# Attention and FFN layer with adapters: three stage borders and one semaphore threshold changed

## Chip, cores and metric

One core of a Trainium2 chip runs the whole program. The metric is the device time of one execution in microseconds, the median over runs.

## What is computed

The input x is 8 sequences of 128 tokens with 512 features. Cut to what matters, the reference is:

```python
c = einsum('bsi,boi->bso', x, cond_weight[ids_a])            # a 512x512 weight per sequence
q, k, v = c @ wq.T, c @ wk.T, c @ wv.T                       # 32 query heads, 8 key heads, 16 wide
a = softmax(causal(rope(q) @ rope(k).T / 4)) @ v             # for 128 tokens all chunks are allowed
x = x + a @ wo.T
y = einsum('bti,oi->bto', x, W) + b + 2 * (x @ A[ids_b]) @ B[ids_b]      # "cond2"
g, u = [y @ deq(Wq).T + 0.02 * (y @ A1 @ B1) for gate, up]   # 1376 wide, int32 levels, step 0.005
h = silu(g) * u
out = x + h @ deq(Wd).T + 0.02 * (h @ A2 @ B2)
```

## The kernel before, in words

The eight sequences are worked in two halves (`i` = 0, 1) of four sequences ("batches", `b` = 0 to 3); a half has 512 tokens, held feature-major as tiles of 128 features by 512 tokens. Precision is kept by splitting an fp32 operand in a rounded part ("hi", written by ScalarE) and a remainder ("lo", written by GpSimd or VectorE). `split3` (L877) makes each product of three matmuls: hi·hi, hi·lo, lo·hi. All five engines run hand-written programs, one block each, joined by counting semaphores; every engine keeps the order in which its block is written, so a wait holds everything behind it.

The stages of a half, with the places that the change touches:

- Adapter matmuls and projections of q, k and v, then rope. SyncE packs q and k through DMAs (L293 to L305).
- Attention. For each batch TensorE computes scores (`scores`, L944), VectorE takes maxima (L716), TensorE transposes them, VectorE writes `shift` (L727), and SyncE sends it by two small DMAs into a row of `q4` (`load_shift`, L316). TensorE's `scores_turned` (L971) of a batch waits for these rows, ScalarE takes exponentials (L488), GpSimd masks them (L626, semaphore `s_p`), and TensorE multiplies them with the values (`values`, L986, bank 0) and with ones (`sums`, L1001, bank 1). VectorE takes reciprocals of the sums (L736). The numerators of the first three batches are copied by ScalarE (L470) and normalised by GpSimd (L609, L613); those of the last are normalised by VectorE in four pieces (`j`, L780), split by ScalarE (L495) and GpSimd (L634). Before the last batch ends GpSimd does `normalise(2)` and `attention_lo(2)` (L629, L630).
- Output projection `wo`: after ten bf16 matmuls on a constant tile (`keep_warm`, L1064) that keep TensorE's clock up, four input tiles j times four output tiles o times `split3`: 48 matmuls, j outermost. `s_wo` is raised for each o in the last j. VectorE adds the residual (L786), ScalarE rounds (L507, `x1` hi), GpSimd makes the remainder (L642, `x1` lo).
- cond2: four input tiles k times four output tiles times `split3`. Its weights `w2` (stored over the last third of `q4`) come from a raw copy in `stage`, loaded by `load_w2` (L324, 1 MB) once all `scores_turned` are done; ScalarE rounds them (L502) and GpSimd makes the remainder (L638, four times 128x512), both after the last batch. 32 small adapter matmuls (L1083) stand before k = 3, and eight matmuls of the adapter's second factor (L1093, L1094) end the stage and raise `s_c2` per o. In half 0 ScalarE and VectorE also convert resident tables here (`resident_hi`, `resident_lo`).
- The gate's low-rank part (L1103, L1104), called "the gate" below, then gate and up projections in 11 steps (L1117 to L1122) and `hidden` (L828: two VectorE operations L832 and L836 on tiles in SBUF), with hi and lo by L534 and L646.
- Down projection in six chunks of weights, m = 11 to 16, c = 0 to 5. Chunk m is converted from integers by VectorE and ScalarE (`convert`, L822 and L512) into `wf[m % 2]` after `wait_convert` (L154), which waits on `s_dn` for the matmuls that read the buffer last. TensorE raises `s_dn` five times in a half (L1151, not for the last chunk); the threshold counts six per half. Chunk 16 holds one half tile. At the end VectorE adds the low-rank part and residual (L864, four times) and scales the result (L869, four times), and SyncE stores it.

Queues: all weight loads, the packing DMAs and the shift rows are issued by SyncE on one hardware queue, in program order. In half 0 SyncE issues two tables (gB 704 KB and dB 256 KB, L343) ahead of `load_shift(1)`.

## Time and profile before

| | us |
|---|---|
| median of 3 runs (lowest, highest) | 402.25 (400.89, 404.22) |
| the profiled execution, its own time | 405.43 |
| its span, first to last instruction | 402.6 |
| outside the span (405.43 - 402.6) | 2.8 |
| mean granted clock of TensorE | 0.961 |

The span is what the rows below divide. The profiled execution is 3.2 us above the median of the three runs, so differences are taken inside the span and then set against the median. Times in rows are microseconds from the span's start; "idle before" in brackets names the engine that ended a wait. Starts of consecutive matmuls of one kind are 0.227 us apart at the full clock; the duration of one (0.39 us) contains its pipeline.

### The profile page before, as it was taken

The page shows a single profiled execution, that of the slowest core. Times are in us where ns is not written, and L with a number is a line of the kernel's source. Part 1 is how long each engine was busy: PE and PEld are TensorE (multiplying, and loading weights), DVE is VectorE, ACT ScalarE, POOL GpSimd, SP SyncE. Part 2 cuts the span into 40 slices and gives each one's busy share as a digit, 9 for nine tenths or more (in the row PEclk, how much of TensorE's full clock was granted, in tenths as well). Part 3 has the DMA queues.
Part 4 walks back from the last instruction along what each step waited for, and adds up shares of the span by engine and source line. Part 5 has one row for each costly group of instructions (what it writes and reads, how often), then busy time and mean ns, then how long its engine had stood idle before and what let it go on. Part 6 is the DMA issues. An engine that isn't in the chain of part 4 may idle for free.

```text
span 402.6 us, 5121 instructions
## 1 busy us (share of the span) xinstructions
PE 370.1 (92%) x1856; PEld 260.0 (65%) x1856; DVE 235.7 (59%) x361; ACT 157.5 (39%) x274; POOL 155.4 (39%) x154
## 2 busy tenths in 40 slices
PE   6999987889989999999999997988899999999893
PEld 2988432223777888887899853422287788888682
DVE  0068685844635579995422777583531548999315
ACT  1256144442633267673002322445331326676200
POOL 6035953566760013324033372457765001424200
PEclk9899989988989999999999998896999999999999
DMA  7953731003213634345084272000502043433002
GB/s 224 409 184 129 264 88 69 3 1 106 87 55 126 241 104 147 115 131 211 0 240 180 78 285 70 15 2 3 209 22 84 0 156 118 145 112 124 0 0 105
DMA packets 21130, 46.72 MB, mean 116 GB/s; under 512 B 2674, under 2 KB 8690, under 8 KB 19826
## 3 DMA queue, kind: packets, MB, share of 16 engines
q1 hardware_dynamic: 18514, 45.28, 32.0%
q10 hardware_dynamic: 2592, 1.13, 1.1%
q8 instruction: 14, 0.23, 0.2%
q14 instruction: 10, 0.08, 0.1%
HBM read 36.31 MB, written 2.10 MB: 95 GB/s over the span
## 4 chain that ended last, share of the span: by engine, by line
PE 72%; DVE 9%; DMA 5%; POOL 5%; issue 3%; ACT 2%; SPq 2%; ACTq 1%; DVEq 0%; POOLq 0%
PE bank L1118 10%; PE bank L1117 10%; PE bank L879 6%; PE bank L880 5%; PE bank L881 5%; PE bank L1147 4%; PE bank L1148 4%; PE bank L1006 4%; PE bank L910 4%; DVE nrm L736 3%; PE bank L996 3%; DMA bias<-in_c_b_dram 3%; PE bank L1122 2%; PE bank L886 2%; PE bank L956 2%
## 5 line engine op out<-in xcount | busy, mean ns | idle before, releaser
L1117 PE MATMUL bank<-arena,wf 128*128 128x512 f32 x176 | 68.5, 389 | 0.0
L1118 PE MATMUL bank<-arena,wf 128*128 128x512 f32 x176 | 68.5, 389 | 0.0
L626 POOL TENSOR_SCALAR_AFFINE_SELECT slots<-slots 128x512 f32<-128x512 f32 x64 | 38.8, 635 | 41.2 <-ACT slots L488 41.1
L488 ACT ACTIVATE slots<-bank 128x512 f32<-128x512 f32 x64 | 33.7, 603 | 47.1 <-PE bank L983 47.0
L716 DVE TENSOR_REDUCE mx<-bank 128x4 f32<-128x512 f32 x64 | 41.0, 682 | 17.2 <-PE bank L960 16.6
L517 ACT ACTIVATE wf<-stage 128x512 fp32r<-128x512 int32 x32 | 20.1, 634 | 57.7 <-PE bank L1122 40.4
L646 POOL TENSOR_TENSOR xc<-slots,xc 128x512 fp32r<-128x512 f32 x8 | 11.0, 1375 | 78.7 <-ACT xc L534 78.7
L736 DVE RECIPROCAL nrm<-bank 128x128 f32<-128x128 f32 x32 | 28.1, 916 | 21.5 <-PE bank L1006 21.5
L1118 PEld LDWEIGHTS bank<-arena,wf 128*128 128x128 f32 x176 | 33.0, 188 | 6.9
L1117 PEld LDWEIGHTS bank<-arena,wf 128*128 128x128 f32 x176 | 33.0, 188 | 6.9
L836 DVE SCALAR_TENSOR_TENSOR slots<-slots 128x512 f32<-128x512 f32 x22 | 32.7, 1485 | 0.8
L646 POOL TENSOR_TENSOR arena<-slots,arena 128x512 fp32r<-128x512 f32 x14 | 19.9, 1424 | 29.6 <-ACT arena L534 29.6
L825 DVE TENSOR_SCALAR wf<-stage 128x512 fp32r<-128x512 int32 x34 | 17.3, 517 | 20.8 <-PE bank L1148 13.6
L983 PE MATMUL bank<-arena,k 64*128 64x512 f32 x64 | 23.5, 526 | 4.3 <-ACT slots L488 2.9
L956 PE MATMUL bank<-maskr 64*128 64x512 f32 x64 | 22.2, 487 | 3.6 <-DVE mx L716 3.4
L983 PEld LDWEIGHTS bank<-arena,k 64*128 64x128 f32 x64 | 10.1, 207 | 23.0 <-ACT slots L488 10.3
L1147 PE MATMUL bank<-arena,wf 128*128 128x512 f32 x56 | 22.2, 397 | 2.8 <-DVE wf L825 2.8
L1006 PE MATMUL bank<-slots,ones 128*32 128x512 f32 x128 | 20.0, 701 | 2.3 <-DVE nrm L736 2.3
L1148 PE MATMUL bank<-arena,wf 128*128 128x512 f32 x56 | 21.8, 390 | 0.0
L996 PE MATMUL bank<-slots,vpad 128*32 128x512 f32 x128 | 20.0, 697 | 2.0 <-POOL slots L626 2.0
L886 PE MATMUL bank<-warm 128*128 128x512 bf16 x64 | 19.5, 442 | 1.1 <-DVE warm L651 1.1
L848 DVE SCALAR_TENSOR_TENSOR slots<-bank,slots 128x512 f32<-128x512 f32 x22 | 15.2, 692 | 7.3 <-ACT slots L542 7.3
(137 smaller groups left out, 774.2 us busy)
## 6 DMA issues: line engine op xcount, KB each, us to landing
stage<-in_gu_q_dram SPq DMA_DIRECT2D x22, 512.0 KB, 3.8
stage<-in_dn_q_dram SPq DMA_DIRECT2D x10, 512.0 KB, 3.2
raw<-in_cond_w_dram SPq DMA_DIRECT2D x4, 1024.0 KB, 8.4
arena<-arena SPq DMA_DIRECT2D x16, 256.0 KB, 2.5
stage<-in_cond_w_dram SPq DMA_DIRECT2D x3, 1024.0 KB, 7.6
arena<-slots SPq DMA_DIRECT2D x8, 256.0 KB, 2.4
stage<-in_c_w_dram SPq DMA_DIRECT2D x2, 1024.0 KB, 4.8
out_dram<-slots SPq DMA_DIRECT2D x8, 256.0 KB, 4.9
```

What stands on the lines that cost most here:

```text
L488: nc.scalar.activation(slots[:, n, :], bank[ST_BANK[(8 * b + n) % 3]][:, :], ACT.Exp, scale=QK_SCALE).then_inc(s_exp, 1)
L626: nc.gpsimd.affine_select(out=p, in_=p, compare_op=ALU.is_ge, fill=0.0, base=0, pattern=[[0, GROUPS], [1, S]], channel_multiplier=-1).then ...
L716: nc.vector.tensor_reduce(mx[:, b % 2, 4 * t:4 * t + 4, j], bank[at][:, :].rearrange("p (g k) -> p g k", g=4), AX_X, ALU.max).then_inc(s_m ...
L736: nc.vector.reciprocal(nrm[:, b % 2, S * j:S * j + S], bank[1][:, S * j:S * j + S]).then_inc(s_rec, 1)
L836: nc.vector.scalar_tensor_tensor(out=u, in0=th, scalar=0.5, in1=u, op0=ALU.mult, op1=ALU.mult).then_inc(s_h, 1)
L983: mm(ps[:, :], k4[rows, g % 4, tokens], q4[rows, g % 4, :, tokens], start=True, stop=True).then_inc(s_ST, 1)
L996: last = mm(bank[0][32 * m:32 * m + 32, :], vpad[:, b, 2 * m + c, :], slots[:, ST_ORDER.index(2 * m + c), :], start=(c == 0), stop=(c == 1 ...
L1006: last = mm(bank[1][32 * m:32 * m + 32, :], ones2[:, c, :], slots[:, ST_ORDER.index(2 * m + c), :], start=(c == 0), stop=(c == 1), tile_po ...
L1117: mm(ps[w][:, :], wt[:, w, k, :], xb[:, 0, k, :], start=(k == 0), stop=False)
L1118: mm(ps[w][:, :], wt[:, w, k, :], xb[:, 1, k, :], start=False, stop=(k == KB - 1))
L1147: mm(bank[4 + o][:, :], wt, hid(n, 0), start=(n == 0), stop=False)
L1148: last = mm(bank[4 + o][:, :], wt, hid(n, 1), start=False, stop=(n == I_TILES - 1))
```

## The change

SyncE: `load_w2` waits for the first stage (`s_cond`) and no longer for the end of the scores, and is issued right after the adapter loads, ahead of the tables and of `load_shift(1)`. ScalarE: the four roundings of `w2` stand before the four pieces of the last batch, and carry the wait for the end of the scores. GpSimd: two of the four `w2` remainders stand before the four pieces of the last batch, two behind. TensorE: in the last batch `sums` precedes `values` (with waits so that each sees its inputs); `wo` runs its first two input tiles as before and then finishes output by output; in cond2 the adapter's first matmuls stand before k = 2 and wait for all of `x1`, and k = 3 is finished output by output with the adapter's second factor. VectorE: `convert(13)` stands before `hidden(10)`, and `convert(15)` before `low_rank(2)`. The threshold on `s_dn` counts five per half.

```diff
@@ -158,7 +158,7 @@
             if 2 <= m < I_TILES + 2:
                 eng.wait_ge(s_gu, i * I_TILES + m - 1)
             elif m >= I_TILES + 2:
-                eng.wait_ge(s_dn, i * D_CHUNKS + m - I_TILES - 1)
+                eng.wait_ge(s_dn, i * (D_CHUNKS - 1) + m - I_TILES - 1)
 
 
         s_wi = [sem(f"s_wi{n}") for n in range(4)]
@@ -322,15 +322,15 @@
                                      ).then_inc(s_srow[b % 2], 16)
 
                 def load_w2():
-                    sp.wait_ge(s_ST, (i + 1) * 8 * NB)
+                    sp.wait_ge(s_cond, (i + 1) * KB)
                     sp.dma_start(stage_flat[:, 0:2048], c2_w).then_inc(s_w2raw, 16)
 
                 load_shift(0)
                 load_lora()
+                load_w2()
                 if i:
                     for b in range(1, NB):
                         load_shift(b)
-                    load_w2()
                 else:
                     for r, parts in enumerate([[(0, gB), (IP, dB)], [(0, uB), (IP, dA)], [(0, gA), (512, uA)]]):
 
@@ -345,7 +345,6 @@
                         if r == 0:
                             for b in range(1, NB):
                                 load_shift(b)
-                            load_w2()
                     sp.wait_ge(s_reshi, 8)
                     sp.wait_ge(s_reslo, 5)
                 for m in range(W_CHUNKS):
@@ -488,6 +487,10 @@
                         nc.scalar.activation(slots[:, n, :], bank[ST_BANK[(8 * b + n) % 3]][:, :], ACT.Exp,
                                              scale=QK_SCALE).then_inc(s_exp, 1)
                 attention_hi(NB - 2)
+                act.wait_ge(s_w2raw, i * 16 + 16)
+                act.wait_ge(s_ST, (i + 1) * 8 * NB)
+                for k in range(KB):
+                    nc.scalar.activation(w2[:, 0, k, :], raw_w2[:, k, :], ACT.Copy).then_inc(s_w2hi, 1)
 
                 b = NB - 1
                 for j in range(GROUPS):
@@ -497,9 +500,6 @@
                 if i == 0:
                     resident_hi(1)
 
-                act.wait_ge(s_w2raw, i * 16 + 16)
-                for k in range(KB):
-                    nc.scalar.activation(w2[:, 0, k, :], raw_w2[:, k, :], ACT.Copy).then_inc(s_w2hi, 1)
                 act.wait_ge(s_lb, (i + 1) * 16 * NB)
                 nc.scalar.activation(loraBp[:, 0, :], loraB[:, :], ACT.Copy, scale=LORA_SCALE).then_inc(s_lbhi, 1)
                 for k in range(KB):
@@ -626,17 +626,22 @@
                         nc.gpsimd.affine_select(out=p, in_=p, compare_op=ALU.is_ge, fill=0.0, base=0,
                                                 pattern=[[0, GROUPS], [1, S]],
                                                 channel_multiplier=-1).then_inc(s_p, 1)
+                def w2_lo(k):
+                    pool.wait_ge(s_w2hi, i * KB + k + 1)
+                    nc.gpsimd.tensor_tensor(w2[:, 1, k, :], raw_w2[:, k, :], f(w2[:, 0, k, :]),
+                                            ALU.subtract).then_inc(s_w2lo, 1)
+
                 normalise(NB - 2)
                 attention_lo(NB - 2)
+                w2_lo(0)
+                w2_lo(1)
                 b = NB - 1
                 for j in range(GROUPS):
                     pool.wait_ge(s_ahi, i * ON + b + j + 1)
                     nc.gpsimd.tensor_tensor(att[:, 1, j, S * b:S * b + S], nrm[:, b % 2, S * j:S * j + S],
                                             f(att[:, 0, j, S * b:S * b + S]), ALU.subtract).then_inc(s_alo, 1)
-                for k in range(KB):
-                    pool.wait_ge(s_w2hi, i * KB + k + 1)
-                    nc.gpsimd.tensor_tensor(w2[:, 1, k, :], raw_w2[:, k, :], f(w2[:, 0, k, :]),
-                                            ALU.subtract).then_inc(s_w2lo, 1)
+                w2_lo(2)
+                w2_lo(3)
                 for k in range(KB):
                     pool.wait_ge(s_x1hi, i * KB + k + 1)
                     nc.gpsimd.tensor_tensor(x1[:, 1, k, :], xres[:, k, :], f(x1[:, 0, k, :]),
@@ -776,6 +781,8 @@
                 b = NB - 1
                 for j in range(GROUPS):
                     reciprocal(b, j)
+                    if j == 0:
+                        dve.wait_ge(s_vals, i * 8 + 2 * b + 2)
                     dve.wait_ge(s_rec, i * 16 + 4 * b + j + 1)
                     nc.vector.tensor_tensor(nrm[:, b % 2, S * j:S * j + S], bank[0][:, S * j:S * j + S],
                                             nrm[:, b % 2, S * j:S * j + S], ALU.mult).then_inc(s_onlast, 1)
@@ -852,12 +859,12 @@
                                                    op1=ALU.add).then_inc(s_u, 1)
                     if n:
                         hidden(n - 1)
+                convert(I_TILES + 2)
                 hidden(I_TILES - 1)
-                for m in range(I_TILES + 2, LATE + I_TILES + 1):
+                for m in range(I_TILES + 3, W_CHUNKS - 1):
                     convert(m)
                 low_rank(2, 0, bank[0])
-                for m in range(LATE + I_TILES + 1, W_CHUNKS):
-                    convert(m)
+                convert(W_CHUNKS - 1)
 
                 for k in range(KB):
                     dve.wait_ge(s_dl, i * KB + k + 1)
@@ -1002,6 +1009,7 @@
 
                     if c == 0 and b:
                         pe.wait_ge(s_rec, i * 16 + 4 * b)
+                    pe.wait_ge(s_p, i * 32 + 8 * b + 4 * c + 4)
                     for m in range(PAIRS):
                         last = mm(bank[1][32 * m:32 * m + 32, :], ones2[:, c, :], slots[:, ST_ORDER.index(2 * m + c), :],
                                   start=(c == 0), stop=(c == 1), tile_position=(0, 32 * m))
@@ -1058,25 +1066,36 @@
                     issue_next(2)
                     values(b, 0)
                     sums(b, 0)
+                sums(NB - 1, 1)
                 values(NB - 1, 1)
-                sums(NB - 1, 1)
 
                 keep_warm(WARM[5], 3)
 
                 if i == 0:
                     pe.wait_ge(s_wolo, 1)
-                for j in range(GROUPS):
+                def project_out(j, o):
+                    return split3(bank[4 + o][:, :], wow[:, 0, j, P * o:P * o + P], wow[:, 1, j, P * o:P * o + P],
+                                  att[:, 0, j, :], att[:, 1, j, :], j == 0, j == GROUPS - 1)
+
+                for j in range(2):
                     pe.wait_ge(s_alo, i * ON + NB + j)
                     for o in range(KB):
-                        last = split3(bank[4 + o][:, :], wow[:, 0, j, P * o:P * o + P], wow[:, 1, j, P * o:P * o + P],
-                                      att[:, 0, j, :], att[:, 1, j, :], j == 0, j == GROUPS - 1)
-                        if j == GROUPS - 1:
-                            last.then_inc(s_wo, 1)
+                        project_out(j, o)
+                for o in range(KB):
+                    for j in range(2, GROUPS):
+                        pe.wait_ge(s_alo, i * ON + NB + j)
+                        last = project_out(j, o)
+                    last.then_inc(s_wo, 1)
+
+                def second(k, o):
+                    split3(bank[o][:, :], w2[:, 0, k, P * o:P * o + P], w2[:, 1, k, P * o:P * o + P],
+                           x1[:, 0, k, :], x1[:, 1, k, :], k == 0, False)
 
                 for k in range(KB):
                     pe.wait_ge(s_w2lo, i * KB + k + 1)
                     pe.wait_ge(s_x1lo, i * KB + k + 1)
-                    if k == KB - 1:
+                    if k == 2:
+                        pe.wait_ge(s_x1, i * KB + KB)
                         pe.wait_ge(s_la, (i + 1) * 16 * NB)
                         for b in range(NB):
                             for kk in range(KB):
@@ -1084,12 +1103,14 @@
                                           xres[:, kk, S * b:S * b + S], start=(kk == 0), stop=(kk == KB - 1),
                                           tile_position=(0, 32 * b))
                             last.then_inc(s_lh, 1)
-                    for o in range(KB):
-                        split3(bank[o][:, :], w2[:, 0, k, P * o:P * o + P], w2[:, 1, k, P * o:P * o + P],
-                               x1[:, 0, k, :], x1[:, 1, k, :], k == 0, False)
+                    if k < KB - 1:
+                        for o in range(KB):
+                            second(k, o)
                 pe.wait_ge(s_lblo, i + 1)
-                pe.wait_ge(s_lhs, i * NB + NB)
                 for o in range(KB):
+                    second(KB - 1, o)
+                    if o == 0:
+                        pe.wait_ge(s_lhs, i * NB + NB)
                     mm(bank[o][:, :], loraBp[:, 0, P * o:P * o + P], lorah[:, :], start=False, stop=False)
                     mm(bank[o][:, :], loraBp[:, 1, P * o:P * o + P], lorah[:, :], start=False,
                        stop=True).then_inc(s_c2, 1)
```

## Rows read from the trace of the kernel before

**Rows 1.** The page, part 1: busy time of each engine

```profile
PE 370.1 (92%) x1856; PEld 260.0 (65%) x1856; DVE 235.7 (59%) x361; ACT 157.5 (39%) x274; POOL 155.4 (39%) x154
```

**Rows 2.** Timeline, half 0, second batch (start us, us, engine, line)

```profile
58.13 0.37 SPq L343 DMA_DIRECT2D stage<-in_gB_dram  x1
...
59.02 20.74 SPq L320 DMA_DIRECT2D arena<-shift  x6
...
63.34 0.50 PE L983 MATMUL bank<-arena,k 64*128 64x512 f32 x2 [1.29 <-DMA arena<-shift]
```

**Rows 3.** DMA issues of 40 to 140 us, last number: us to landing

```profile
stage<-in_c_w_dram SPq DMA_DIRECT2D x1, 1024.0 KB, 4.8
...
arena<-shift SPq DMA_DIRECT2D x8, 8.0 KB, 1.9
```

**Rows 4.** Windows: PE busy (x), PEld, DVE, ACT, POOL, PEclk, DMA, GB/s

```profile
291.36:302.52 11.16, 11.16 (x48) 8.93 (x48) 4.57 (x8) 4.76 (x10) 6.99 (x8) 1.00 0.14 41
...
60.70:62.05 1.35, 1.35 (x15) 0.12 (x4) 0.00 (x0) 0.00 (x0) 0.00 (x0) 1.00 0.96 358
111.80:115.20 3.40, 3.40 (x8) 2.64 (x9) 1.26 (x1) 2.10 (x4) 3.40 (x3) 0.51 0.00 0
```

**Rows 5.** Timeline, half 1, second batch

```profile
251.86 21.37 SPq L320 DMA_DIRECT2D arena<-shift  x6
...
256.80 0.50 PE L983 MATMUL bank<-arena,k 64*128 64x512 f32 x2
```

**Rows 6.** Timeline, half 0, from the last batch to the gate

```profile
95.19 1.28 POOL L613 TENSOR_TENSOR xc<-nrm,xc 128x512 fp32r<-128x512 f32 x1 [0.74 <-ACT xc L474]
...
98.71 0.47 PE L879 MATMUL bank<-xc,wow 128*128 128x512 f32 x1
...
103.99 6.41 POOL L638 TENSOR_TENSOR arena<-stage,arena 128x512 fp32r<-128x512 f32 x4 [1.85 <-ACT arena L502]
...
111.77 0.66 PE L879 MATMUL bank<-arena 128*128 128x512 f32 x1 [1.89 <-POOL arena L642]
...
129.26 0.47 PE L1103 MATMUL bank<-arena,guA 128*128 128x512 f32 x1 [0.30 <-DVE arena L809]
```

**Rows 7.** Timeline of POOL, half 1, after the last batch

```profile
288.42 1.27 POOL L613 TENSOR_TENSOR xc<-nrm,xc 128x512 fp32r<-128x512 f32 x1 [0.74 <-ACT xc L474]
```

**Rows 8.** Timeline of PE, half 1, cond2 and gate

```profile
303.38 0.47 PE L879 MATMUL bank<-arena 128*128 128x512 f32 x1 [0.86 <-POOL arena L642]
...
319.16 0.50 PE L1103 MATMUL bank<-arena,guA 128*128 128x512 f32 x1 [0.21 <-DVE arena L809]
```

**Rows 9.** Timeline, half 0, start of the down projection

```profile
181.03 1.38 POOL L646 TENSOR_TENSOR arena<-slots,arena 128x512 fp32r<-128x512 f32 x1 [2.70 <-ACT arena L534]
...
181.29 1.66 DVE L836 SCALAR_TENSOR_TENSOR slots<-slots 128x512 f32<-128x512 f32 x1
...
182.88 0.68 DVE L832 SCALAR_TENSOR_TENSOR slots<-slots 128x512 f32<-128x512 f32 x1
183.59 0.69 DVE L836 SCALAR_TENSOR_TENSOR slots<-slots 128x512 f32<-128x512 f32 x1
183.70 3.16 POOL L646 TENSOR_TENSOR arena<-slots,arena 128x512 fp32r<-128x512 f32 x2 [1.29 <-ACT arena L534]
...
185.77 0.49 PE L1147 MATMUL bank<-arena,wf 128*128 128x512 f32 x1 [0.48 <-DVE wf L825]
```

**Rows 10.** Timeline, half 1, down projection and end

```profile
376.93 0.50 PE L1147 MATMUL bank<-arena,wf 128*128 128x512 f32 x1 [1.71 <-DVE wf L825]
...
394.31 0.43 DVE L825 TENSOR_SCALAR wf<-stage 128x512 fp32r<-128x512 int32 x1 [4.31 <-PE bank L1148]
394.77 2.49 DVE L864 SCALAR_TENSOR_TENSOR slots<-bank,xres 128x512 f32<-128x512 f32 x4
394.79 0.50 PE L1147 MATMUL bank<-arena,wf 128*128 128x512 f32 x1 [0.59 <-DVE wf L825]
...
397.17 2.72 DVE L869 SCALAR_TENSOR_TENSOR slots<-bank,scale,slots 128x512 f32<-128x512 f32 x4
```

## Prediction

> **What bounds the kernel now.** I read the page first: TensorE is busy for 92% of the span [rows 1], and no other engine for more than 59%. So a gain must come from a hole in TensorE's work, from a stretch at the lower clock, or from the tail after its last matmul; and anything that opens a new hole costs its full length. The chain of waits, read next, follows TensorE nearly throughout, and the timelines around its changes of engine say how long each hole is. I price the clean pace from the windows: 48 matmuls of wo in 11.16 us at granted clock 1.00 [rows 4], which is 0.227 us each plus the last one's pipeline. The holes that the change touches:
>
> - Half 0, batch 1: TensorE waits 1.29 us for the shift rows [rows 2].
> - Half 0, between wo and cond2: 1.89 us for GpSimd's remainder of x1 [rows 6], and behind it TensorE stands at 1.2 GHz: granted clock 0.51, 8 matmuls in 3.40 us [rows 4], where the clean pace gives 1.8. Half 1 has the same hole with 0.86 us and no lower clock [rows 8].
> - Down projection: after chunk 12 TensorE resumes at 185.77 in half 0 and after a hole of 1.71 us in half 1 [rows 9, 10]; half 1 has another of 0.59 us before its last eight matmuls [rows 10].
>
> **The change, part by part** (all against the profiled execution, span 402.6 us).
>
> *A. The w2 load ahead of the shift rows.* In half 0 SyncE issues the table gB at 58.13, dB next, and the shift rows from 59.02; TensorE can go on at 63.34, 4.3 us later, though such rows land in 1.9 us in the median [rows 2, 3]. They queue behind the tables on the one queue. The change puts 1024 KB (1.05 MB) more ahead of them. The queue moved 358 GB/s while it was full [rows 4]: 1.05 MB / 358 GB/s = 2.9 us; the whole landing of the w2 load less that of a small one gives 4.8 - 1.9 = 2.9 us too [rows 3]. Bounds: 0, if small rows pass a large load (against it speaks the 4.3 us), and 4.8 us, a whole landing. I take +2.9. Everything in the batch follows TensorE, so no later slack eats it: the hole grows from 1.3 to 4.2 us. In its wake comes the clock. A hole of 1.89 us was followed by 3.4 us at 1.2 GHz that cost 3.40 - 1.82 = 1.6 us [rows 4, 6]; one of 1.29 us was not followed by any. After 4.2 us I expect the fall, and here VectorE's maxima hide a little of it: +1.4, bounds 0 and 2.5 (one and a half such stretches). In half 1 there are no tables. The load goes out just before the shift rows at 251.86, and TensorE needs them at 256.80, 4.9 us later [rows 5]; a w2 landing is 4.8 us [rows 3]. +0.1, bounds 0 and 1.5. What the early load gives: nothing, since ScalarE found w2 landed long before it converted it.
>
> *B. Sums before values in the last batch.* The first reciprocal starts one group of 8 matmuls (about 1.0 us) earlier, and so do the four pieces. TensorE issues the same number of matmuls and its ten warming ones, and wo's first matmul (98.71 [rows 6]) stands right behind these. It is not bound by the later pieces: one arrives every 1.2 us, and an input tile of wo takes 12 x 0.227 = 2.7 us. By itself 0, bounds -0.1 and 0. The added waits see semaphores that the neighbouring group already waited for.
>
> *C. Two w2 remainders ahead of the last batch's pieces.* GpSimd ends `attention_lo(2)` at 95.19 + 1.28 = 96.47 in half 0 and at 289.69 in half 1 [rows 6, 7]. Now two 128x512 remainders come first. Such an operation took 1.27 us beside reciprocals [rows 7] and 1.6 in the mean beside VectorE's table work [rows 6]; I take 1.27, as here only reciprocals run. Then comes the first piece, 0.46 us: ready at 96.47 + 2.54 + 0.46 = 99.5 in half 0, and at 292.7 in half 1. TensorE began wo at 98.71 and 291.36 [rows 4, 6]. So it waits: +0.9 and +1.4. ScalarE's four roundings in front (2.2 us) end before GpSimd gets there. Bounds: 0 if the chip starts the pieces no later than now, and +1.9 each (1.6 for an operation). The new holes might bring the clock down, as 1.89 us did and 0.86 did not: +0.3 for both, bounds 0 and 3.2.
>
> *D. wo and cond2 finished output by output.* s_wo of the first output comes after 30 matmuls and not after 39, 9 x 0.227 = 2.0 us earlier. VectorE 0.7, ScalarE 0.65 and GpSimd 1.3 us follow: ready 30 x 0.227 + 0.25 + 2.7 = 9.8 us after wo's start, while wo lasts 10.9. The hole before cond2 closes, if GpSimd's w2 remainders are out of its way: the last two end some 4 us after wo's start in both halves (in half 0 the four ran until 103.99 + 6.41 = 110.4 and made that hole [rows 6]). At the end of cond2 the outputs are 5 matmuls apart, so the first is ready 3.4 us before the last matmul and not 1.4, and the gate starts at once. Without holes the way from wo's first matmul to the gate's takes what half 1 took, less its holes with their refilled pipelines: 319.16 - 291.36 = 27.8, less 1.4, is 26.4 us [rows 4, 8]. Half 1: -1.4. Half 0 took 129.26 - 98.71 = 30.55 us [rows 6]: -4.1. What is late next in half 0 is the adapter: its products (VectorE, 2.8 us) are done as the first output of k = 3 ends, and the table guA just before `s_c2`; I see 0.3 to 1.7 us of room. Bounds: half 0 -4.1 and -2.5 (the clock part not regained), half 1 -1.4 and -0.9.
>
> *E. Down projection.* The recount lets half 1 convert chunk 13 after c = 0, as half 0 does. But `convert(13)` now stands before `hidden(10)` on VectorE, and ScalarE's own conversion of chunk 13 waits for the two roundings of h behind it. Before, VectorE ran L832 at 182.88 and L836 at 183.59 with GpSimd's remainder asking at 183.70 [rows 9], after both had begun. The conversion (0.43 us where GpSimd is still [rows 10]) moves L832 to 183.3, so GpSimd asks while L832 runs. That is the order of one step before: GpSimd at 181.03, then L836 at 181.29 takes 1.66 us and not 0.69 [rows 9]. So `hidden(10)` ends at 184.0 + 1.66 = 185.7 (before: 184.3), ScalarE rounds (0.6) and converts (0.6), and TensorE resumes at 186.95 and not at 185.77: +1.2 in half 0. Half 1 has the same offsets from its chunk 12, so TensorE resumes 1.8 us after it, where now it loses as much [rows 10]: 0. The second hole of half 1 (0.59, with its refill 0.75 us) goes: -0.75. And the tail: L864 runs four times from 394.77 and holds L869 until 397.17, though TensorE's first output was there at 394.79 + 0.34 + 0.39 = 395.5 [rows 10]. With chunk 16 converted early, L864 runs under c = 4: -1.65. Together -1.2; bounds -3.4 and +0.5.
>
> The Trainium skill (SBUF — State Buffer, Who interferes with whom) says that a VectorE instruction with two inputs in SBUF and a GpSimd one that reads SBUF hold the shared port for a whole instruction, and the other blocks. Both operations of `hidden` are of that kind, and the 1.66 us agrees. It speaks against the new order. By it E is as summed; without a lock it would be R1's, below.
>
> **Sum.** A 2.9 + 1.4 + 0.1, C 0.9 + 1.4 + 0.3, D -4.1 - 1.4, E +1.2 - 2.4: 7.0 - 5.5 - 1.2 = +0.3 us. The profiled execution itself, 405.43 us, would become 405.7. Its own place, 3.2 us above the median, is not the change's, so I move the median by the same amount: 402.25 + 0.3, rounded to 402.6 us, +0.1%.
>
> **The rivals.**
>
> *R1, the port falls the other way.* L836 follows L832 closely, and if VectorE takes the port for both, `hidden(10)` is late by 0.4 us only. TensorE then resumes 0.15 us later in half 0 and 1.0 us earlier in half 1: E is 0.15 - 1.0 - 2.4 = -3.25 and the whole -1.8: 400.5 us. For it: VectorE issued L836 0.03 us after L832's end (182.88 + 0.68, 183.59 [rows 9]). Against it: the 1.66 us at 181.29.
>
> *R2, the shift rows don't queue.* If the 4.3 us that they took in half 0 had another cause than a queue, A is 0 and the whole 0.3 - 4.4 = -4.1: 398.2 us. For it: the rows are 8 KB, and no row shows on which of the 16 DMA engines they wait. Against it: the two tables were in flight just then, and the median of all eight is 1.9 [rows 3].
>
> *R3, slower: the load of w2 decides.* The place is `scores_turned` of batch 1. The tables and w2 together keep the rows back 3.4 us, TensorE stays at 1.2 GHz for 5 us behind it (2.5), and in half 1 the rows land 1.0 us too late and the fall follows (1.6): A is 8.5 and not 4.4, the whole +4.4: 406.7 us. It decides the sign as soon as A passes 4.1 us. For it: the 4.9 us of room in half 1 are one landing and no more. Against it: the low clock of half 0 lasted 3.4 us, not 5.
>
> *R4, the change doesn't do what it says.* Only the recount: half 1's first hole stays, by E. It is in the sum. If the second stays as well, +2.4: 405.0 us.
>
> **Chances and range.** The forecast with its own spread of 2 us either way 0.45, R1 0.15, R2 0.12, R3 0.22, R4 0.06. A measurement of this kernel tells about 1% from no change, 4 us. Faster by over 1% (under 398.2): half of R2 (0.06), a part of R1 (0.04), and the forecast with its terms near their lower bounds (0.07): 0.17. Slower by over 1% (over 406.3): most of R3 (0.16) and the forecast with C and A near their upper bounds (0.04): 0.20. Within 1%: 0.63. The range for 8 in 10 is 398.0 to 406.9 us: it holds the rivals' times and leaves out both far ends of A and E.
>
> **What would show it.** In the profile after: (1) the hole before the second batch of half 0 is about 4 us, named for the shift DMA, with granted clock 0.5 behind it; (2) wo starts on GpSimd's first piece, with a hole of 0.9 us in half 0 and 1.4 us in half 1; (3) no hole between wo and cond2, nor before the gate, 26.4 us from wo to the gate in both halves; (4) the last L836 of the gate stage takes 1.66 us in both halves, and TensorE's hole before c = 2 is 1.5 to 1.8 us in both; (5) no hole before c = 5 in half 1, and L869 starts right behind the first output of the last chunk. A hole under 2 us at (1) makes the forecast wrong to the fast side; a fall of the clock at (2) in both halves, or a hole in half 1's batch 1, to the slow side.

## The result, and the profile after

The changed kernel takes 407.49 us, the median of 8 runs (402.67 to 408.53), and the kernel before 401.36 us beside it (8 runs, 398.05 to 404.22). The ratio is 1.0136 with a 95% interval of 1.0098 to 1.0174: the change made the kernel slower, by about 5.5 us. (Ratios are formed from all executions of both kernels in their faster state, so they differ a little from the quotient of the two medians, which are 6.1 us apart.) The forecast was 402.6 us, +0.1%, with a range of 398.0 to 406.9 us, which on its base of 402.25 us is -1.1% to +1.2%. The median lies 0.6 us above the top of that range, nearest to the rival R3 (406.7 us); the interval of the ratio starts inside the range. So no difference was forecast, and a loss that is clear of noise was measured.

The profiled execution of the changed kernel is the quickest of its eight, 402.67 us with a span of 400.9 us. A second profiled execution of the same kernel (called "the second profile" below, 407.62 us, span 405.9 us, its own ratio 1.0102, 1.0053 to 1.0151) lies near the median; where the two differ, both are shown.

TensorE's busy time on the page of the kernel after, as in [rows 1]: the number of its instructions and its busy time are the same. This quickest execution is itself 1.7 us shorter in span than the profiled one of the kernel before, so the loss is to be sought in the second profile and in the other runs.

```profile
PE 369.5 (92%) x1856; PEld 260.6 (65%) x1856; DVE 234.2 (58%) x361; ACT 157.6 (39%) x274; POOL 151.6 (38%) x154
```

The timeline of the kernel after, half 0, second batch, answers to [rows 2]; then half 1, which answers to [rows 5]:

```profile
58.19 0.41 SPq L326 DMA_DIRECT2D stage<-in_c_w_dram  x1
58.70 0.38 SPq L343 DMA_DIRECT2D stage<-in_gB_dram  x1
...
59.60 1.30 SPq L320 DMA_DIRECT2D arena<-shift  x2
...
65.91 0.50 PE L990 MATMUL bank<-arena,k 64*128 64x512 f32 x2 [0.26 <-DMA arena<-shift]
...
252.05 0.41 SPq L326 DMA_DIRECT2D stage<-in_c_w_dram  x1
...
252.64 1.18 SPq L320 DMA_DIRECT2D arena<-shift  x2
...
257.71 0.50 PE L990 MATMUL bank<-arena,k 64*128 64x512 f32 x2
```

In half 0 TensorE resumes at 65.91 where it was 63.34: 2.6 us later. The idle time named is 0.26 us: TensorE was slow in front of the hole, not idle in it. The windows of the kernel after show it (columns as in [rows 4]):

```profile
51.10:64.80 13.70, 12.57 (x44) 5.57 (x48) 8.01 (x15) 4.34 (x8) 4.88 (x8) 0.50 0.54 186
64.80:92.10 27.30, 22.41 (x138) 7.31 (x130) 17.64 (x26) 14.43 (x29) 16.84 (x24) 1.00 0.02 4
```

In this execution TensorE ran the end of the first batch at a granted clock of 0.50 (1.2 GHz). That alone kept it busy until 65.65, so the late rows cost only the last 0.26 us, and the 2.6 us are no measure of them; behind the hole the clock is 1.00. The low clock began at 51.1, before the w2 load was issued (58.19). The second profile had less of the low clock in front and shows the holes openly, in both halves:

```profile
60.10 1.28 SPq L320 DMA_DIRECT2D arena<-shift  x2
...
66.65 0.79 PE L990 MATMUL bank<-arena,k 64*128 64x512 f32 x2 [3.86 <-DMA arena<-shift]
...
254.66 1.18 SPq L320 DMA_DIRECT2D arena<-shift  x2
...
260.87 0.50 PE L990 MATMUL bank<-arena,k 64*128 64x512 f32 x2 [2.81 <-DMA arena<-shift]
```

The line of half 1 is the one to look at: 2.81 us idle where the profile of the kernel before has no such hole [rows 5]. From 254.66 to 260.87 are 6.2 us between the issue of the rows and TensorE's going on.

From the last batch to the gate, both halves, the kernel after (answers to [rows 6, 8]):

```profile
97.82 2.50 POOL L631 TENSOR_TENSOR arena<-stage,arena 128x512 fp32r<-128x512 f32 x2
...
100.87 0.47 PE L886 MATMUL bank<-xc,wow 128*128 128x512 f32 x1 [1.05 <-POOL xc L641]
...
111.86 0.39 PE L886 MATMUL bank<-arena 128*128 128x512 f32 x1
...
127.16 0.39 PE L1124 MATMUL bank<-arena,guA 128*128 128x512 f32 x1
...
293.69 0.50 PE L886 MATMUL bank<-xc,wow 128*128 128x512 f32 x1 [1.45 <-POOL xc L641]
...
320.05 0.39 PE L1124 MATMUL bank<-arena,guA 128*128 128x512 f32 x1
```

GpSimd's two remainders of w2 stand in front (97.82, 2.50 us), so wo waits for GpSimd's first piece, 1.05 and 1.45 us. Behind that nothing waits: cond2 and the gate start at their turn, 26.3 and 26.4 us after wo, with no bracket on either line.

The start of the down projection in both halves, and the end, the kernel after (answers to [rows 9, 10]):

```profile
181.01 0.68 DVE L839 SCALAR_TENSOR_TENSOR slots<-slots 128x512 f32<-128x512 f32 x1
181.50 1.33 POOL L651 TENSOR_TENSOR arena<-slots,arena 128x512 fp32r<-128x512 f32 x1 [1.30 <-ACT arena L534]
181.73 1.66 DVE L843 SCALAR_TENSOR_TENSOR slots<-slots 128x512 f32<-128x512 f32 x1
183.31 0.41 DVE L832 TENSOR_SCALAR wf<-stage 128x512 fp32r<-128x512 int32 x1
...
184.67 0.47 PE L1168 MATMUL bank<-arena,wf 128*128 128x512 f32 x1 [1.59 <-DVE wf L832]
...
377.56 0.47 PE L1168 MATMUL bank<-arena,wf 128*128 128x512 f32 x1 [1.59 <-DVE wf L832]
...
390.64 2.48 DVE L871 SCALAR_TENSOR_TENSOR slots<-bank,xres 128x512 f32<-128x512 f32 x4
395.18 2.73 DVE L876 SCALAR_TENSOR_TENSOR slots<-bank,scale,slots 128x512 f32<-128x512 f32 x4 [2.05 <-PE bank L1169]
```

The last L843 takes 1.66 us and not 0.69, because GpSimd asks at 181.50, while L839 runs. At the end L871 runs 4.5 us ahead of L876, which now waits 2.05 us for TensorE instead of for L871.

The whole by stretches. Each number is the difference of two starts in a timeline (the last stretch goes to the end of the last L869, L876 after); the forecast's column adds the terms of its sum that fall there.

| stretch | before, us | forecast | after | second profile |
|---|---|---|---|---|
| start to half 0's second batch | 63.3 | +2.9 | +2.6 | +3.3 |
| to wo of half 0 | 35.4 | +2.4 | -0.4 | +1.6 |
| wo to the gate, half 0 | 30.55 | -4.1 | -4.3 | -4.2 |
| to half 1's first adapter matmul | 75.7 | +1.2 | +1.0 | +1.0 |
| to wo of half 1 | 86.4 | +1.6 | +3.5 | +5.6 |
| wo to the gate, half 1 | 27.8 | -1.4 | -1.4 | -1.5 |
| to the last output | 80.7 | -2.4 | -2.9 | -2.9 |
| sum | 399.9 | +0.2 | -2.0 | +2.9 |

Five rows are near the forecast. The row "to wo of half 0" is 1 to 3 us below it, as the kernel before had a low clock there too (0.90 in the mean from 63.34 to 98.71; 0.95 and 0.88 after). The row "to wo of half 1" is 2 to 4 us above it. In the second profile this is the hole for the shift rows, 2.81 us, with others. In the first it is not: there the rows cost nothing, and a wait of 1.65 us for the adapter weights at the start of the half makes most of the difference.

### The profile page after: what moved, and what is told of

Same layout as the page of the kernel before. It is cut to its first block, busy times and chain, and to the rows that moved or that the text cites. A ratio compares the mean times of both kernels' runs of the same rounds, so it can differ in the third digit from the quotient of the medians.

```text
span 400.9 us, 5131 instructions
## 1 busy us (share of the span) xinstructions
PE 369.5 (92%) x1856; PEld 260.6 (65%) x1856; DVE 234.2 (58%) x361; ACT 157.6 (39%) x274; POOL 151.6 (38%) x154
## 4 chain that ended last, share of the span: by engine, by line
PE 64%; DMA 9%; DVE 8%; POOL 8%; issue 5%; SPq 3%; ACT 2%; ACTq 1%; DVEq 0%; POOLq 0%
PE bank L1138 10%; PE bank L1139 10%; PE bank L886 7%; PE bank L887 6%; PE bank L888 6%; POOL slots L626 3%; DMA bias<-in_c_b_dram 3%; PE bank L1168 3%; PE bank L1169 3%; PE bank L1143 2%; DMA arena<-shift 2%; DMA stage<-in_cond_w_dram 2%; DVE mx L721 2%; PE bank L917 2%; PE bank L963 2%
## 5 line engine op out<-in xcount | busy, mean ns | idle before, releaser
L843 DVE SCALAR_TENSOR_TENSOR slots<-slots 128x512 f32<-128x512 f32 x22 | 34.6, 1573 | 0.8
L651 POOL TENSOR_TENSOR arena<-slots,arena 128x512 fp32r<-128x512 f32 x14 | 19.0, 1355 | 32.2 <-ACT arena L534 32.2
L832 DVE TENSOR_SCALAR wf<-stage 128x512 fp32r<-128x512 int32 x34 | 14.0, 418 | 21.6 <-PE bank L1169 14.5
L963 PE MATMUL bank<-maskr 64*128 64x512 f32 x64 | 23.3, 512 | 3.6 <-DVE mx L721 3.4
L893 PE MATMUL bank<-warm 128*128 128x512 bf16 x64 | 20.5, 459 | 1.1 <-DVE warm L656 1.1
L1014 PE MATMUL bank<-slots,ones 128*32 128x512 f32 x128 | 18.7, 672 | 2.4 <-DVE nrm L741 2.4
L967 PE MATMUL bank<-wf,arena 64*128 64x512 f32 x64 | 19.8, 471 | 0.0
```

What stands on the lines that cost most here:

```text
L651: nc.gpsimd.tensor_tensor(hid(n, 1), slots[:, U_SLOT[n % 4], :], f(hid(n, 0)), ALU.subtract).then_inc(s_hlo, 1)
L843: nc.vector.scalar_tensor_tensor(out=u, in0=th, scalar=0.5, in1=u, op0=ALU.mult, op1=ALU.mult).then_inc(s_h, 1)
L963: mm(bank[S_BANK[(n + r) % 3]][:, :], maskr[rows, 0, :], maskr[rows, 1:2, :].broadcast_to([64, GROUPS, S]), start=True, stop=False)
```

## The experiments

Ratios are against the kernel before on the same chip, with the 95% interval. The changed kernel is at 1.0136 and, run again, at 1.0102. The difference of two ratios is uncertain by 0.5 to 0.8%, 2 to 3 us.

### Undoing and repeating the early load

**a_alone**: the kernel before with part A only.

```diff
                 load_lora()
+                load_w2()
                 if i:
                     for b in range(1, NB):
                         load_shift(b)
-                    load_w2()
```

(and the same in half 0, and the wait on `s_cond`.)

> Part A alone on the kernel before: the w2 load stands ahead of the tables and of load_shift(1); nothing else changes. The forecast's step A: +4.4 us (+1.1%), a hole of about 4 us before the second batch of half 0 that ends on the shift DMA, and none or under 1 us in half 1. Rival R3 (this load decides): +8 us (+2%), with a wait for the shift rows in half 1 too. Rival R2 (the rows pass the load, or hide): within 1 us of before.

**a_undone**: the changed kernel without part A, the mirror of the edit above.

> The changed kernel with part A taken back: load_w2 stands where it was, after the other shift rows and with the wait for the end of the scores; ScalarE's early rounding waits for it. The forecast's steps give 5.5 - 4.4 = +1.1 us against before (the measured +5.5 us of the whole less A), if A was sized right; R3 gives -3 us (-0.7%), all of the loss being A; if A is cheap the kernel stays near +5 us (+1.3%). The wait for the w2 landing may hold ScalarE by under 1 us in half 0, where GpSimd's queue hides it.

**after_again**: the changed kernel, unchanged, beside the four kernels below.

> The changed kernel again, unchanged, beside new runs of before. A alone gave +1.1% and the rest without A gave -1.1%, which add up to nothing, where the first comparison of the whole gave +1.36%. If the parts add up, this run shows 0 to +0.5% and the first comparison was high by its draw of chips and clock states; if the parts hurt each other (the hole of A and the holes of C and E each keep TensorE at 1.2 GHz longer), it shows +1.0 to +1.7% again.

Measured: a_alone 1.0109 (1.007 to 1.0147), 407.37 us; a_undone 0.9886 (0.9834 to 0.9938), 398.99 us; after_again 1.0102, 407.73 us. Part A alone costs 1.1%, 4.4 us (2.8 to 5.9), just the forecast's term; that the sizes agree doesn't show that its parts were right. In the changed kernel A costs more: from 0.9886 to 1.0102 or 1.0136 are 2.2 to 2.5%, 9 to 10 us. after_again confirms that the first comparison was no accident. None of the three expectations of a_undone foresaw it; R3's (-0.7%) was the nearest to the -1.1%. The rest of the change (B to E) gives 1.1%, 4.6 us, uncertain by 2 us, where the forecast's terms make 4.1.

In a_alone half 1's second batch shows the late rows too, though with little idle time:

```profile
252.57 1.18 SPq L320 DMA_DIRECT2D arena<-shift  x2
...
257.94 0.50 PE L982 MATMUL bank<-arena,k 64*128 64x512 f32 x2 [0.58 <-DMA arena<-shift]
```

### Is it the place on the queue?

**w2_second**: the changed kernel with w2 issued behind the rows of batch 1 instead of ahead of them; still two batches earlier than in the kernel before.

```diff
                 load_lora()
-                load_w2()
                 if i:
                     for b in range(1, NB):
                         load_shift(b)
+                        if b == 1:
+                            load_w2()
```

(and the same two lines in half 0's loop.)

> The changed kernel with the w2 load one place later on the queue: behind the tables and behind load_shift(1), still ahead of the third batch's shift rows, still early. If A is the queue in front of the second batch's rows, its whole cost goes: the hole before batch 1 of half 0 is 0 to 1.3 us, the time is that of the kernel with A undone, -1.1% against before (-0.6 to -1.6%). If the early load costs by its traffic or by its place before the scores' end, it stays at +0.5% or more.

Measured: 0.9874 (0.9834 to 0.9914), 398.46 us, 9.3 us below after_again on the same chip: one place later on the queue, and the whole cost of A is gone. The expectation was met in the time; the hole before half 0's second batch was to be 0 to 1.3 us and is 2.58 us, 2.37 in combo below, where TensorE has the full clock in front of it. Half 1 of w2_second, timeline and window:

```profile
251.33 1.18 SPq L320 DMA_DIRECT2D arena<-shift  x2
...
252.55 1.23 SPq L326 DMA_DIRECT2D stage<-in_c_w_dram  x1
...
254.73 0.50 PE L993 MATMUL bank<-arena,k 64*128 64x512 f32 x2 [0.73 <-DMA arena<-shift]
```

```profile
251.33:254.73 3.40, 2.67 (x21) 0.71 (x19) 1.93 (x4) 0.95 (x2) 1.95 (x4) 1.00 0.29 68
```

Rows that are first on the queue let TensorE go on 3.4 us after their issue; behind w2 it is 6.2. And note the window: at the full clock TensorE was done 2.67 us after the issue.

### Which half pays?

**early_half0** keeps w2 ahead of the rows in half 0 only, **early_half1** in half 1 only.

```diff
                 load_lora()
-                load_w2()
+                if i == 0:
+                    load_w2()
                 if i:
                     for b in range(1, NB):
                         load_shift(b)
+                        if b == 1:
+                            load_w2()
```

(early_half1: the reverse.)

> The changed kernel, but the load of w2 stays ahead of the shift rows in half 0 only; in half 1 it is issued just behind the rows. Theory (the surplus over the forecast's term A is half 1's: its rows come 5 to 6 us after their issue and the room was 3.4 to 4.9 us, hole up to 2.8 us and the low clock behind it): the hole ahead of half 1's second batch is gone, time about 3 to 4 us under the changed kernel, +0.2% to +0.5% on the kernel before. Rival (all of it is half 0's): no gain, +1.1% as before. Rival by the forecast's 0.1 us for half 1: within 0.1% of the changed kernel.

> The mirror: w2 ahead of the shift rows in half 1 only, in half 0 behind them. Theory (half 1 pays up to 2.8 us of hole and its clock): about 3 us above the kernel with w2 second in both halves (-1.3%), so -0.4% to -0.6% on the kernel before. By the forecast (0.1 us in half 1): -1.2%. If half 1 pays nearly all of it: +0.5% or more.

Measured: early_half0 1.0022 (0.9965 to 1.0079), early_half1 1.0009 (0.9959 to 1.0059). Against w2_second (0.9874) half 0 costs 1.5%, 6.0 us, and half 1 costs 1.35%, 5.4 us; both together cost 9.2 us. Each of these differences is uncertain by about 0.7%, 3 us, so the halves can't be split finely. The theory's figure for early_half0 (+0.2 to +0.5%) was met. What can be told: half 1 pays 3.2 us by the one difference (both less half 0) and 5.4 us by the other (early_half1 less w2_second). The second by itself, 5.4 with its 3 us either way, excludes the forecast's 0.1 and its bound of 1.5. The expectation of early_half1 was too low as well, since it still took most of the cost to be half 0's. Half 1 of early_half1:

```profile
253.06 1.18 SPq L320 DMA_DIRECT2D arena<-shift  x2
...
258.52 0.50 PE L992 MATMUL bank<-arena,k 64*128 64x512 f32 x2 [1.75 <-DMA arena<-shift]
```

### Taking back C and E

**c_undone** puts all four remainders of w2 behind the last batch's pieces again; ScalarE's four roundings stay in front of them:

```diff
                 attention_lo(NB - 2)
-                w2_lo(0)
-                w2_lo(1)
...
-                w2_lo(2)
-                w2_lo(3)
+                for k in range(KB):
+                    w2_lo(k)
```

> The changed kernel with part C taken back on GpSimd: all four w2 remainders stand behind the four pieces of the last batch; ScalarE's roundings stay early. The forecast: wo starts 0.9 us earlier in half 0 and 1.4 in half 1 and no other hole comes, so 2.3 to 2.6 us less than the changed kernel, +3 us (+0.75%) against before. If the new holes cost the clock as well (their fall in many runs): 4 to 5 us less, near before. If GpSimd's remainders are then late for cond2, a hole of up to 1 us comes back there.

**e_undone** puts `convert(13)` behind `hidden(10)` again:

```diff
-                convert(I_TILES + 2)
                 hidden(I_TILES - 1)
+                convert(I_TILES + 2)
```

> The changed kernel with hidden(10) ahead of convert(13) again; the recount and the place of convert(15) stay. By the port reading of step E TensorE's hole before c = 2 falls from 1.6 us to about 0.5 us in both halves: 2.2 us less than the changed kernel, +3.3 us (+0.8%) against before. If the order is harmless and the port row was chance: no difference, +5.5 us (+1.35%).

**recount** is the kernel before with the threshold alone:

```diff
-                eng.wait_ge(s_dn, i * D_CHUNKS + m - I_TILES - 1)
+                eng.wait_ge(s_dn, i * (D_CHUNKS - 1) + m - I_TILES - 1)
```

> The kernel before with the threshold on s_dn alone: five per half, every order as before. Half 1 then converts chunk 13 behind hidden(10) as half 0 does: hole before c = 2 from 1.71 to about 0.5 us, no hole before the last matmuls, and L864 under the matmuls: -1.2 - 0.75 - 1.65 = -3.6 us (-0.9%). If the tail is bound by something else, -1.2 to -2 us (-0.4%).

Measured: c_undone 1.0038 (0.9988 to 1.0088), 402.8 us. Against the changed kernel's 1.0102 that is 0.6%, 2.6 us better, the size of term C, but with an uncertainty just as large (0.7%). In its trace no hole stands before wo in either half; from wo to the gate half 0 takes 27.1 us, 0.8 more than with C, so part of the gain is paid back in cond2. The missing hole is not C's doing alone, as combo shows below.

e_undone 0.9989 (0.996 to 1.0019), 402.22 us. Here the trace is sharper than the time. Timeline of e_undone, half 0, to be laid beside 181.01 to 184.67 above:

```profile
181.31 0.68 DVE L839 SCALAR_TENSOR_TENSOR slots<-slots 128x512 f32<-128x512 f32 x1
182.03 0.69 DVE L843 SCALAR_TENSOR_TENSOR slots<-slots 128x512 f32<-128x512 f32 x1
182.13 3.17 POOL L651 TENSOR_TENSOR arena<-slots,arena 128x512 fp32r<-128x512 f32 x2 [1.29 <-ACT arena L534]
...
184.21 0.50 PE L1168 MATMUL bank<-arena,wf 128*128 128x512 f32 x1 [0.49 <-DVE wf L832]
```

GpSimd asks at 182.13, after L843 has begun, and L843 takes 0.69 us. The hole before c = 2 is 0.49 and not 1.59 us. From the gate to the end of half 0 the changed order takes 76.66 us and the old one 75.57; in half 1 from the gate to TensorE's last matmul 76.38 and 75.29. The order costs 1.09 us in each half. The measured time came down by 1.1 to 1.5%, 4.5 to 6 us, more than these 2.2 us, which the expectation had; its uncertainty is about 2 us, and what the rest is stays open.

recount 0.9852 (0.9804 to 0.9901), 397.2 us: one number changed, and 1.5% faster. The end of its timeline:

```profile
383.84 2.48 DVE L864 SCALAR_TENSOR_TENSOR slots<-bank,xres 128x512 f32<-128x512 f32 x4
388.38 2.73 DVE L869 SCALAR_TENSOR_TENSOR slots<-bank,scale,slots 128x512 f32<-128x512 f32 x4 [2.05 <-PE bank L1148]
```

From the gate of half 1 to the last output it takes 76.9 us, the kernel before 80.7 and the changed kernel 77.9. So the trace accounts for 3.8 of the 6 us (4.0 to 7.9 by the interval), and 3.6 were expected. The same profile also has no low clock in half 0 between its second batch and wo.

### The best version, and two edits on it

**combo**: the changed kernel with A, C and the new order of E taken back (the diffs above): what stays are B, D, ScalarE's early roundings of w2, `convert(15)` ahead of `low_rank(2)` and the recount.

> The changed kernel with three parts taken back at once: the w2 load late (A), all GpSimd remainders behind the pieces (C), hidden(10) ahead of convert(13) (E). Left are the orders of wo and cond2 (D), the early roundings on ScalarE, sums first, the recount and the place of convert(15). By the forecast's terms: D -5.5, recount and tail -3.6: -9 us, -2.2% against before (-1.7 to -2.7%). If GpSimd's remainders are late for cond2 in half 0, a hole of up to 1 us comes back before it.

**combo_early**: combo with A put on again. **combo_rows_first**: combo with half 0's rows of batch 1 ahead of the tables too:

```diff
+                        if r == 0:
+                            load_shift(1)
                         for at, src in parts:
...
                         if r == 0:
-                            for b in range(1, NB):
+                            for b in range(2, NB):
                                 load_shift(b)
```

> The combined version (w2 second, last weight loads late, old order of convert and hidden) with the load of w2 put ahead of the shift rows again: part A by itself in the fastest surroundings. If A costs what it did alone on the kernel before (4.4 us): -0.8%. If it costs what it costs inside the changed kernel (8 to 9 us): +0.1% to +0.4%. If A's cost was only an accident of clock: -1.9%, no difference.

> The combined version with half 0's shift rows issued ahead of the two table loads gB and dB too. Theory (a row load lands after what stands ahead of it on SP's queue): the hole of 2.4 us (1.3 us in the kernel before) ahead of half 0's second batch shrinks under 0.5 us, time 1.3 to 3 us under the combined version, -2.3% to -2.6% on the kernel before. Rival (the hole is the wait for the issue's own turn on SP, not for the tables): same hole, -1.9%.

Measured: combo 0.9809 (0.9771 to 0.9848), 394.01 us, 1.9% faster than the kernel before (2.2% were expected) and 2.9% faster than the changed one by the ratios (3.4% by the medians on one chip, 394.01 against 407.73 us). Over recount alone (0.9852) it gains 0.4% with an uncertainty of 0.6%: that D and the rest bring anything beyond the recount is not shown by the times. combo_early 0.9983 (0.9939 to 1.0028): A costs 1.7%, 7.0 us here. The price lies between the two of the expectation, nearer the second. combo_rows_first 0.9831 (0.9749 to 0.9912): no gain over combo that can be told.

The trace of combo also shows what C's account left out. The four remainders stand behind the pieces again, and still TensorE waits for GpSimd's first piece before wo, 0.90 us in half 0 and 0.66 in half 1 (1.04 and 0.96 in combo_rows_first):

```profile
95.51 2.19 ACT L494 ACTIVATE arena<-stage 128x512 fp32r<-128x512 f32 x4 [0.18 <-DMA stage<-in_c_w_dram]
...
97.61 0.49 ACT L499 ACTIVATE xc<-nrm 128x128 fp32r<-128x128 f32 x2
...
98.57 0.47 PE L885 MATMUL bank<-xc,wow 128*128 128x512 f32 x1 [0.90 <-POOL xc L640]
```

ScalarE's early roundings of w2 (L494) run until 97.7 and hold the rounding of the first piece (L499), which VectorE had ready at 95.97. The recount's kernel, with the roundings where they were, starts wo without a wait. In c_undone and combo_early TensorE came later by comparison: its warming matmuls began 1.25 us after the first rounding and not 0.17 us before it, and the same delay was hidden.

combo_early shows half 1 with the full clock, and with it the largest hole that any run has in half 1. Timeline, then windows:

```profile
251.41 1.18 SPq L320 DMA_DIRECT2D arena<-shift  x2
...
257.81 0.50 PE L988 MATMUL bank<-arena,k 64*128 64x512 f32 x2 [4.18 <-DMA arena<-shift]
```

```profile
250.00:253.60 3.60, 3.51 (x26) 0.98 (x22) 2.58 (x4) 1.90 (x4) 2.40 (x4) 1.00 0.58 157
253.62:257.81 4.19, 0.01 (x3) 0.01 (x2) 0.00 (x0) 0.00 (x0) 0.00 (x0) 1.00 0.41 166
258.90:262.30 3.40, 3.40 (x14) 1.18 (x17) 2.48 (x4) 1.51 (x4) 2.40 (x4) 0.51 0.00 0
```

At the full clock TensorE runs out of work 2.2 us after the rows' issue (251.41 to 253.62), stands for 4.2 us, and 1.1 us after it has resumed it works at 1.2 GHz. And this is the window of the kernel before over the stretch that the forecast took as its room:

```profile
251.86:256.80 4.94, 4.94 (x28) 1.82 (x24) 2.58 (x4) 2.17 (x4) 2.44 (x4) 0.66 0.07 20
```

The 4.9 us of room were read from an execution in which TensorE stood at a granted clock of 0.66 over just this stretch. The room was made of slow matmuls. recount, with the same order of loads, met the place at the full clock, and there even rows that are first on the queue come late:

```profile
247.23 1.18 SPq L320 DMA_DIRECT2D arena<-shift  x2
...
251.04 0.50 PE L983 MATMUL bank<-arena,k 64*128 64x512 f32 x2 [1.01 <-DMA arena<-shift]
```

combo_rows_first did what was expected of the hole; a gain in time can't be told (-1.7%, where -2.3 to -2.6% were expected and the interval reaches -2.5%). Issued first, the rows leave no idle time in half 0, but TensorE had the low clock in front and arrives no earlier than combo does (63.18).

```profile
58.29 1.18 SPq L320 DMA_DIRECT2D arena<-shift  x2
...
63.17 0.50 PE L991 MATMUL bank<-arena,k 64*128 64x512 f32 x2
```

```profile
58.00:61.40 3.40, 3.40 (x16) 1.88 (x20) 1.97 (x4) 2.17 (x4) 2.19 (x4) 0.51 0.29 77
```

## Why the prediction was right or wrong, point by point

- **A, half 0 (+2.9, +1.4 clock).** The queue term is right. In the lists of DMA issues the rows land 5.7 to 5.9 us after their issue in all seven profiles with the load ahead of them there, and 3.7 us in the kernel before; TensorE goes on 6.2 to 6.7 us after their issue instead of 4.3. About half a microsecond more is SyncE's own: the w2 issue stands ahead of two tables and the rows (58.19 to 58.70). R2, no queueing, is out: w2_second undoes it by order alone. The hole and the clock behind it came only in part: the hole was 0.26 us in the profile of the result, where the forecast looked for about 4, and in the seven profiles it runs from 0.26 to 4.87 us. Where it was 3.08 us or longer (four of them) a stretch at about half the clock began during the hole or within 2 us of its end; where it was 2.32 us or shorter (three) none followed. That is no rule: in early_half1, which has the load behind the rows in half 0, a hole of 1.97 us there was followed by one. Half 0 cost 3.8 to 6.0 us by the runs, 3 us either way; 4.3 was forecast.
- **A, half 1 (+0.1): the step that failed.** It set one landing of w2, 4.8 us, against 4.9 us of room, and both sides were off. TensorE doesn't wait for w2 but for the rows behind it, which are issued 0.5 us later and still need their own way. The queue term of half 0 holds in half 1 too: the rows land 4.4 to 5.2 us after their issue in the seven profiles with the load ahead of them in half 1, and 1.8 to 2.7 us where they are first (before, a_undone, w2_second, early_half0, recount, combo). So TensorE goes on 5.4 us (a_alone and e_undone), 5.5 (early_half1), 6.2 (second profile) and 6.4 us (combo_early) after the issue of the rows, against 3.4 to 4.1 us in w2_second, recount and combo, which waited for rows that were first. The room is 4.8, 4.9, 3.7, 3.4 and 2.2 us in the same five, shortest at the full clock (1.00 in combo_early), and 4.8 to 4.9 us only where TensorE is slow (0.64 in a_alone, 0.68 in e_undone). The holes of 0.5 to 4.2 us are the difference; in the first profile and in c_undone TensorE was slow enough to have none. The bound of 1.5 us was too small, and so was R3's 1.0 us of lateness at the full clock; this half costs 3 to 5 us by the runs. R3 had the right mechanism and the right sign. It had 0.22, where the forecast had 0.45.
- **B (0).** Not tested by itself.
- **C (+0.9, +1.4, clock +0.3).** The holes came as forecast, 1.05 and 1.45 us in the first profile, 0.89 and 0.79 in the second. But they are not the remainders' alone: with these taken back, ScalarE's early roundings still hold wo by 0.66 to 1.04 us wherever TensorE arrives early (combo, combo_rows_first). The forecast gave the roundings no price, because GpSimd came later still; that holds only with C in place. So what C costs by itself is not shown. As for its clock term, three holes before wo were 1.93 to 2.03 us long (half 1 of w2_second and of e_undone, half 0 of early_half1); each was followed by a low clock, and the way to the gate took 27.9 us and not 26.3. Behind the holes of 0.66 to 1.45 us it took 26.3 to 26.4.
- **D (-4.1, -1.4).** The stretch came out as forecast, 26.3 us in half 0 and 26.4 in half 1. No run takes D out, so its worth is read from the traces alone. But of the 30.55 us in half 0 of the kernel before, 1.6 were the low clock behind the hole of 1.89 us. In a_alone and recount, with the same order and no such fall, the stretch is 28.9 us. So D in half 0 is worth 2.6 us in some executions and 4.3 in others, as the bounds -4.1 and -2.5 had it. The forecast took the profile's accident for the usual case.
- **E (+1.2, 0, -0.75, -1.65).** The mechanism is right in each part: L843 takes 1.66 us, the hole before c = 2 is 1.59 us in both halves, the second hole of half 1 is gone, and L876 waits for TensorE. The order costs 1.09 us a half. The tail of half 1 gained 2.9 us, 0.5 more than forecast. R1 (the port falls the other way) and R4 (the recount does nothing) are out. The Trainium skill (SBUF — State Buffer, Who interferes with whom) says that issue order decides which of the two engines blocks. This case agrees: the same instruction takes 0.69 us where GpSimd asks 0.10 us after its start (e_undone) and 1.66 us where GpSimd asks 0.23 us before it.
- **The sum.** B to E gave 4.6 us, forecast 4.1; with 2 us of uncertainty, the recount larger than forecast and the early roundings not priced, part of this agreement is luck. A cost 9 to 10 us in their company, forecast 4.4. The difference is the error, and by early_half0 and early_half1 most of it is half 1's share of A. How that share divides into hole and clock behind it was not tested. One hole has no part in any step: up to 1.65 us at the start of half 1, for the adapter weights. It is 0.8 us in the second profile and in a_alone, 0.9 in a_undone and absent in the kernel before, c_undone and e_undone, so it is not A's alone; its cause wasn't tried.

Why A costs 4.4 us on the kernel before, 7.0 on combo and 9 inside the changed kernel isn't settled. The intervals are 2.8 to 5.9 us for the first, about 2.4 us either way for the second and 2.6 for the third, so the first and the third don't share a price. What the profiles show fits a price that depends on TensorE's pace in front of the place, but it is one execution of each kernel: a_alone's met half 1 with a slow TensorE and a hole of 0.6 us, combo_early's with a fast one and 4.2 us.

The profile's list of DMA issues in half 1 of the kernel after, between 250 and 262 us, has the 1 MB load land in 4.9 us and the 8 KB rows, issued 0.6 us behind it, in 4.4, against 1.9 us in [rows 3]: both land at about the same moment. The Trainium skill (DMA: Bandwidth & Descriptors, Queues, rings and completion order) says that each DMA engine takes the work of one queue in order, and that the completion is signalled only after every earlier write of that engine; this case agrees.

```profile
stage<-in_c_w_dram SPq DMA_DIRECT2D x1, 1024.0 KB, 4.9
...
arena<-shift SPq DMA_DIRECT2D x2, 8.0 KB, 4.4
```

## What to carry to other kernels

A large load with slack must not stand ahead of a small transfer that an engine is about to wait for; one place further back on the queue cost nothing that could be measured here and saved 9 us. Before slack is read from a trace, the granted clock over it is to be read: slack measured on slow matmuls is gone when the clock is full, and a gain measured across a fall of the clock is only sometimes there. Of a bundle of edits each is worth its own run: here one number (the recount) gave -1.5%, where the whole bundle gave +1.4% and the bundle without three of its parts -1.9%. And a part that costs nothing only because another part is slower in the same place (the early roundings beside C) costs something once the other is taken away.

## What the chip showed that was not expected

- The low clock came at different places in executions of the same kernel. The first profile of the changed kernel spent 51.1 to 64.8 us at a granted clock of 0.50, with TensorE busy in 12.57 of these 13.7 us; the second profile had 0.71 over 57.0 to 62.8 us and then 0.50 from 65.1 to 71.9 us, beginning inside its hole of 3.86 us (62.79 to 66.65):

```profile
57.00:62.80 5.80, 5.71 (x29) 2.13 (x29) 2.86 (x5) 2.14 (x4) 2.41 (x4) 0.71 0.66 218
65.10:71.90 6.80, 5.25 (x20) 2.36 (x24) 2.58 (x4) 2.17 (x4) 2.45 (x4) 0.50 0.07 25
```

- A hole that ends in a wait for DMA can shrink in the profile while the DMA is later: 1.29 us before [rows 2] and 0.26 us after, though the rows landed 5.8 us after their issue and not 3.7. The start of the waiting instruction is no measure either: here it moved by 2.6 us, and a slow TensorE would have moved it by 2.3 without any wait. The times from issue to landing are to be compared.
- Behind a large load, small rows for which TensorE waited took 5.4 to 6.4 us from issue to use in half 1, more than the large load's own landing of 5.0 to 5.2 us in these executions.
